# A new order of the work behind attention, softmax sums turned by transposes, and epsilon added on VectorE

**Trace summary.** How to read it: one execution, slowest core, us unless ns; L and a number is a source line. 1 busy time by engine, 2 the same in 40 slices (tenths; PEclk the granted TensorE clock), 3 DMA queues, 4 the chain that set the end, 5 groups by cost and what they waited for, 6 DMA issues and landing times.

```text
span 1481.3 us, 31418 instructions
## 1 busy us (share of the span) xinstructions
PE 1461.9 (99%) x12809; PEld 1268.7 (86%) x12809; DVE 1376.5 (93%) x1480; ACT 1160.6 (78%) x1189; POOL 196.9 (13%) x143
## 2 busy tenths in 40 slices
PE   8999999999999999999999999999999999999997
PEld 5688998888888898888889899888988889989874
DVE  8999999999999999999999999999999999999877
ACT  5787788877887877878778787787788877787884
POOL 7100110011100100001100011001110001000243
PEclk9999999999999999999999999999999999999999
DMA  1010222210222220122220222220222221132220
GB/s 49 1 7 4 16 8 9 10 7 11 8 9 11 9 15 4 7 11 8 16 9 3 9 9 16 9 9 4 15 9 9 10 8 5 5 60 10 9 9 29
DMA packets 19360, 17.30 MB, mean 12 GB/s; under 512 B 9936, under 2 KB 15568, under 8 KB 19216
## 3 DMA queue, kind: packets, MB, share of 16 engines
q1 hardware_dynamic: 19216, 15.28, 19.8%
HBM read 5.71 MB, written 1.05 MB: 5 GB/s over the span
## 4 chain that ended last, share of the span: by engine, by line
PE 95%; DVE 3%; issue 1%; POOL 1%; ACT 0%; DMA 0%; DVEq 0%; ACTq 0%; POOLq 0%
PE ps L856 47%; PE ps L815 32%; PE ps L898 8%; PE ps L966 7%; DVE chunk_max L619 1%; DVE chunk_max L761 1%; DVE xn L586 0%; POOL rstd L327 0%; DVE stats L575 0%; PE ps L823 0%; POOL var_eps L324 0%; DMA x_first<-in_x_dram 0%; DVE x_sb L703 0%; DVE xn L736 0%; DVE attn L688 0%
## 5 line engine op out<-in xcount | busy, mean ns | idle before, releaser
L643 DVE TENSOR_TENSOR probs_lo<-probs,probs_hi 128x1024 fp32r<-128x1024 f32 x512 | 647.2, 1264 | 66.1 <-ACT probs_hi L447 54.9
L440 ACT ACTIVATE probs<-ps 128x1024 f32<-128x1024 f32 x512 | 526.2, 1028 | 231.8 <-PE ps L815 231.8
L619 DVE TENSOR_REDUCE chunk_max<-ps 128x2 f32<-128x1024 f32 x496 | 603.1, 1217 | 1.9 <-PE ps L898 1.8
L447 ACT CAST probs_hi<-probs 128x1024 fp32r<-128x1024 f32 x512 | 538.8, 1052 | 16.3
L815 PE MATMUL ps<-staged 64*128 64x512 f32 x3072 | 476.7, 402 | 0.9 <-ACT probs L440 0.9
L856 PE MATMUL ps<-probs_hi,values_hi 64*128 64x512 f32 x2040 | 455.1, 404 | 0.5 <-ACT numer L539 0.4
L856 PE MATMUL ps<-probs_hi,values_lo 64*65 64x512 f32 x2040 | 441.4, 390 | 0.0
L856 PE MATMUL ps<-probs_lo,values_hi 64*128 64x512 f32 x2040 | 441.2, 389 | 0.0
L815 PEld LDWEIGHTS ps<-staged 64*128 64x128 f32 x3072 | 320.6, 185 | 45.0 <-issue 10.4
L856 PEld LDWEIGHTS ps<-probs_lo,values_hi 64*128 64x128 f32 x2040 | 231.3, 184 | 58.3
L856 PEld LDWEIGHTS ps<-probs_hi,values_hi 64*128 64x128 f32 x2040 | 230.5, 184 | 24.2 <-issue 5.4
(11 more groups left out here) (107 smaller groups left out, 509.4 us busy)
## 6 DMA issues: line engine op xcount, KB each, us to landing
recip<-recip SPq DMA_DIRECT2D x31, 256.0 KB, 11.1
wp<-in_w_pair_dram SPq DMA_DIRECT2D x8, 257.0 KB, 2.7
x_first<-in_x_dram SPq DMA_DIRECT2D x4, 256.0 KB, 3.4
out_dram<-xn SPq DMA_DIRECT2D x4, 256.0 KB, 2.3
ffn<-in_w_ffn_dram SPq DMA_DIRECT2D x1, 832.0 KB, 12.9
wo<-in_w_out_dram SPq DMA_DIRECT2D x8, 64.0 KB, 1.8
max_rows<-minus_max SPq DMA_DIRECT2D x32, 4.0 KB
sums<-numer SPq DMA_DIRECT2D x31, 4.0 KB, 2.0
```

Source lines behind the costliest of these rows:

```text
L440: nc.scalar.activation(probs[:, g % 2, :].rearrange("p (b c) -> p b c", c=CH), ps[:, SC:SC + 2, :], ACT.Exp, scale=SCALE).then_inc(probs_r ...
L447: nc.scalar.copy(probs_hi[:, g % 4, :], probs[:, g % 2, :]).then_inc(hi_ready, 1)
L619: nc.vector.tensor_reduce(chunk_max[:, k % 2, :, t, c], ps[:, a:a + 2, :], AX.X, ALU.max).then_inc(aux_free, 2)
L643: nc.vector.tensor_tensor(probs_lo[:, g % 4, :], probs[:, g % 2, :], probs_hi[:, g % 4, :].bitcast(F32), ALU.subtract).then_inc(lo_ready, 1)
```

**Old kernel.**

| what | us |
|---|---|
| median of three runs | 1483.72 |
| the profiled execution, its own time | 1483.09 |
| its span in the trace | 1481.3 |
| PE busy | 1461.9 (99%) |
| DVE busy | 1376.5 (93%) |
| ACT busy | 1160.6 (78%) |
| POOL busy | 196.9 (13%) |
| granted TensorE clock, share of full | 0.999 |
| first instruction of the stage list (ACT copy of the numerators, L546) | starts at 1446.95 |
| last DVE instruction (L736, y of chunk 3) | 1477.90, takes 0.69 |

**Reference program.**

```
x  = input, 2048 tokens x 128, f32
a  = LN(x);  q, k, v = split(a @ W.T + b), 16 heads of 64
o  = softmax(q k.T / 8) v, per head, over all 2048 tokens
x  = x + LN(o @ out_w.T + out_b)
z  = LN(x)
f, i, g = sigmoid(z @ wf.T + c0 @ uf.T + bf), sigmoid(... wi, ui, bi), tanh(... wc, uc, bc)
c  = f * c0 + i * g          # one step, c0 = in_c
y  = x + LN(tanh(z @ wo.T + c @ uo.T + bo))
LN(x) = (x - mean) / sqrt(var + 1e-5)
```

**Change tried.** The scaling z_norm of chunk 2 leaves the last attention round and comes behind the copy of the numerators. All numbers of `after` are new, so each engine's stages have a new order: on PE, gate_i of chunk 1 runs ahead of "sums"; on DVE, c 3 comes ahead of h_norm 1, h_moments 2 ahead of y 1, and shift 3 after c 3; on ACT, x1 of chunk 3 comes last. Epsilon is added by DVE right behind the statistics in all layer norms, 16 times in the kernel, and POOL keeps the power alone. The eight products with a 1x1 identity that turn the sums become eight transposes.

```diff
--- before.py
+++ after.py
@@ -61,21 +61,22 @@
     in_rounds = {21: (("attn_moments", 0),), 22: (("x1_shifted", 0), ("z_moments", 0)), 23: (("z_norm", 0),),
                  24: (("attn_moments", 1),), 25: (("x1_shifted", 1), ("z_moments", 1)), 26: (("z_norm", 1),),
                  27: (("bias_rows", 0),), 29: (("attn_moments", 2),),
-                 30: (("x1_shifted", 2), ("z_moments", 2), ("shift", 2)), 31: (("z_norm", 2),)}
+                 30: (("x1_shifted", 2), ("z_moments", 2), ("shift", 2))}
 
 
 
     after = (
-        (("gate_i", 0), ("gate_g", 24), ("gate_f", 32), ("h_z", 50), ("mix", 61), ("c", 68), ("h", 88),
-         ("h_moments", 108), ("h_rstd", 122), ("h_norm", 139), ("y", 150)),
-        (("gate_g", 41), ("gate_i", 70), ("mix", 101), ("gate_f", 106), ("h_z", 123), ("c", 132), ("h", 145),
-         ("h_moments", 164), ("h_rstd", 178), ("h_norm", 192), ("y", 211)),
-        (("x1", 20), ("zT", 62), ("z_copy", 69), ("gate_i", 79), ("gate_f", 98), ("gate_g", 115), ("mix", 157),
-         ("h_z", 173), ("c", 176), ("h", 194), ("h_moments", 218), ("h_rstd", 232), ("h_norm", 247), ("y", 258)),
-        (("numerators", -5), ("sums", 9), ("out", 15), ("recips", 16), ("attn", 25), ("attn_moments", 49),
-         ("attn_rstd", 63), ("x1_shifted", 77), ("shift", 88), ("z_moments", 89), ("z_rstd", 102), ("z_norm", 121),
-         ("x1", 133), ("zT", 136), ("z_copy", 144), ("gate_g", 155), ("gate_i", 164), ("mix", 184), ("gate_f", 185),
-         ("c", 203), ("h_z", 204), ("h", 216), ("h_moments", 235), ("h_rstd", 248), ("h_norm", 265), ("y", 276)))
+        (("gate_i", 29), ("gate_g", 38), ("gate_f", 55), ("h_z", 64), ("mix", 66), ("c", 74), ("h", 92),
+         ("h_moments", 114), ("h_rstd", 129), ("h_norm", 146), ("y", 157)),
+        (("gate_i", 0), ("gate_f", 47), ("gate_g", 77), ("mix", 108), ("h_z", 120), ("c", 139), ("h", 148),
+         ("h_moments", 171), ("h_rstd", 186), ("h_norm", 205), ("y", 231)),
+        (("z_norm", 10), ("x1", 15), ("zT", 86), ("z_copy", 88), ("gate_g", 103), ("gate_i", 111), ("gate_f", 133),
+         ("mix", 164), ("c", 184), ("h_z", 185), ("h", 199), ("h_moments", 218), ("h_rstd", 233), ("h_norm", 255),
+         ("y", 266)),
+        (("numerators", -5), ("sums", 9), ("out", 19), ("recips", 21), ("attn", 31), ("attn_moments", 53),
+         ("attn_rstd", 67), ("x1_shifted", 83), ("z_moments", 94), ("z_rstd", 109), ("z_norm", 127), ("zT", 142),
+         ("z_copy", 145), ("gate_g", 159), ("gate_i", 168), ("gate_f", 176), ("mix", 191), ("c", 198), ("shift", 202),
+         ("h_z", 209), ("h", 222), ("x1", 240), ("h_moments", 242), ("h_rstd", 257), ("h_norm", 273), ("y", 284)))
 
     def tail(self):
         items = [(at, c, stage) for c, stages in enumerate(self.after) for stage, at in stages]
@@ -319,10 +320,7 @@
         @block.gpsimd
         def _(pool):
             def rstd_of(kind, c):
-                of, to = (attn_moments, attn_rstd) if kind == ALN else (moments, rstd)
-                pool.wait_ge(moments_ready[kind], c + 1)
-                nc.gpsimd.tensor_scalar(var_eps[:, 4 * c:4 * c + 4], of[:, 4 * c:4 * c + 4, 1], EPS, None,
-                                        ALU.add).then_inc(var_ready[kind], 1)
+                to = attn_rstd if kind == ALN else rstd
                 pool.wait_ge(var_ready[kind], c + 1)
                 nc.gpsimd.tensor_tensor(to[:, 4 * c:4 * c + 4], var_eps[:, 4 * c:4 * c + 4], minus_half[:, :],
                                         ALU.pow).then_inc(rstd_ready[kind], 1)
@@ -578,6 +576,9 @@
                 for j in range(4):
                     ins = nc.vector.bn_aggr(to[:, 4 * c + j, :], stats[:, 4 * c + j, :])
                 ins.then_inc(moments_ready[kind], 1)
+                ve.wait_ge(moments_ready[kind], c + 1)
+                nc.vector.tensor_scalar(var_eps[:, 4 * c:4 * c + 4], to[:, 4 * c:4 * c + 4, 1], EPS, None,
+                                        ALU.add).then_inc(var_ready[kind], 1)
 
             def normalise(kind, c, dst, src):
                 ve.wait_ge(rstd_ready[kind], c + 1)
@@ -1058,9 +1059,9 @@
                     pe.wait_ge(last_numer, 2)
                     for j in range(4):
                         for e in range(2):
-                            ins = nc.tensor.matmul(ps[:, SUMS, 2 * j + e:2 * j + e + 1],
-                                                   numer[DH:DH + 1, e * CH + j * P:e * CH + (j + 1) * P],
-                                                   ident[DH:DH + 1, DH:DH + 1], start=True, stop=True)
+                            ins = nc.tensor.transpose(ps[:, SUMS, 2 * j + e:2 * j + e + 1],
+                                                      numer[DH:DH + 1, e * CH + j * P:e * CH + (j + 1) * P],
+                                                      ident[DH:DH + 1, DH:DH + 1])
                     ins.then_inc(sums_full, 1)
                 elif stage == "out":
```

**Forecast.** The prediction took DVE, almost never idle in the last 34 us once chunk 3's projection is there, as the bound. 1.26 + 1.8 - 1.2 + 0.1 = 1.96 us won, from 1483.72 to 1481.8 us, range 1480.4 to 1483.4.

**Outcome.** The kernel needs nearly the same time, 0.17% less.

The kernel after the change takes 1480.66 us (median of 17 runs, 1479.79 to 1482.68) against 1483.44 us for the kernel before, timed beside it. The ratio is 0.9983 with a 95% interval of 0.9976 to 0.9989: 0.17% less (0.19% by the medians), clear of no change, and not told apart from the 0.2% line, which lies inside the interval.

What follows compares the result with a forecast made beforehand.

Steps and rivals of the forecast that it cites:

- The early start: Behind attention, chunk 3: projection starts near 1449.45 instead of 1450.71, attn near 1450.75 instead of 1452.01, 1.26 us earlier.
- What starts the projection: Chunk 3's projection waited for DVE's copy of the numerators, not the sums; with copy first, z_norm fits while PE turns sums.
- The waits: DVE behind attn of chunk 3: two long waits for POOL's power, 1.00 and 1.24 us; 1.8 of 2.24 us won.
- The work: DVE behind attention: six added epsilons, each 0.13 us plus waiting for statistics, taken as 0.2 us; 1.2 us added.
- The start of the kernel: Four epsilons at the start about repay themselves, as does a shorter chain to the first transposes; 0.1 us won.
- The way to the other side: Last attention rounds: epsilons delay DVE's rounding, late ACT gates move waits; 1.8 us lost, 1485.5 us; slower by over 0.2%: 0.05.

**Why the prediction was right, and which terms were off.**

The main cause of the 0.17% is the early start of chunk 3. From the last copy of the numerators on ACT to the scaling of the projected chunk ("attn") the kernel took 4.37 us before and 2.62 us after, 1.75 of the 2.95 us won behind attention; DVE's waits, less the added work, give the other 1.20 us. The early start takes two parts of the change together. The copy of the numerators on DVE now stands ahead of the scaling z_norm of chunk 2, and the sums are turned by eight transposes in 0.65 us where products took 1.94 us. With the transposes alone put into the kernel before, that stretch was 4.32 us and the time 1483.12 us, ratio 0.9999. With the new order alone put into it, products and POOL's epsilon kept, the stretch was 3.92 us. With z_norm alone put back ahead of the copy it was 4.19 us, and the time 1482.40 us against 1480.66 us. With the products alone put back it was 3.91 us, and the time 1482.53 us. So the transposes alone won 0.05 us of the stretch, the order alone 0.45 us, and the two together 1.75 us: most of each part's gain is hidden behind the other's until both are there.

Point by point:

- **What starts the projection.** The prediction said that in the kernel before the projection waited for the copy on DVE and not for the sums, and that with the copy first it would follow the sums. That is what the runs show: before, the projection was released by the copy, 0.38 us after the products had ended; with the copy first and the products kept, it started 1.87 us after the first product with no wait for DVE. The prediction also had the scaling z_norm of chunk 2 fit in while PE turns the sums. It runs longer than that, from 1448.17 to 1449.29 us, but is through before the projection lets attn start at 1449.75 us, so it costs nothing.
- **The early start, put at 1.26 us, was 1.75 us.** This is the term that was most off. Eight transposes were put at 1.0 us, from four transposes of a full 128x128 tile that took 0.60 us. Turning one row into a column is cheaper: 0.65 us for eight, and the projection began 0.58 us after the first, where 1.06 us were reckoned. That is 0.48 us of the 0.49 us missing.
- **What the products cost against the transposes.** They took 1.94 us in 16 matmuls against 0.65 us in 8, three times as long. The Trainium skill, page "TensorE: Matmul & The Clock Gate", section "Terms", gives trn2's transpose mode as 4x faster for FP32; this trace agrees in direction, with a factor of 3.0 for these short rows.
- **The waits, put at 1.8 us won, were 2.02 us.** The two long waits of DVE, 1.00 and 1.24 us, are both gone in the kernel after. All the time that DVE stands idle from attn to the last result fell from 2.86 to 0.84 us. The 1.8 us were most of 2.24 us by a guess and not worked out, so that they came near is in part luck; the wait of 1.24 us was itself 0.93 us in another run with the same code from attn on.
- **The work, put at 1.2 us lost, was 0.82 us.** In the same stretch DVE was busy 23.72 us before and 24.54 us after. An epsilon took 0.17 us, not 0.13 us. Set against the kernel with the same order and epsilon on POOL, the operation behind an aggregation started 0.19 to 0.21 us later in four places; in the two others it is a scaling that without the epsilon starts only when its power is there, 0.03 us behind POOL, and it started 0.06 and 0.08 us later. Waits and work together give the 1.20 us won behind attn.
- **Which part removes the waits was left open, and the runs show that the parts stand in for each other.** From attn to the last result the kernel before took 26.58 us. With epsilon on DVE and the old order it took 25.56 us, with the new order and epsilon on POOL 24.87 and 25.66 us in two kernels that share this part, with both 25.38 us (25.38 and 25.39 us in the two others that have both). Once the new order is there (c of chunk 3 ahead of the scaling h_norm of chunk 1), epsilon on DVE takes 1.09 or 0.30 us more of idle time away, by which of the two kernels it is set against, and adds 0.81 us of work: 0.28 us won or 0.51 us lost. With epsilon back on POOL the kernel took 1480.35 us, ratio 0.9979 (0.9969 to 0.9988), against 0.9983 (0.9976 to 0.9989) for the whole change. These runs do not tell whether that is a gain or a loss.
- **The start of the kernel, put at 0.1 us won, gave 0.06 us.** The first transposes began 3.34 us after the first statistics before and 3.28 us after. When attention begins, near 39 us, that 0.06 us is still there, counted from the first statistics, which began 0.11 us later in the trace of the kernel after. Whether it reaches the end cannot be seen over the scatter.
- **The way to the other side** was epsilons in the last attention rounds that hold up the rounding on DVE, and gates that come late on ACT, so that waits only move. The four kernels with epsilon on DVE reached the last copy of the numerators at 1447.13, 1447.75, 1448.73 and 1448.44 us, those with it on POOL at 1447.64, 1448.65, 1447.82 and 1448.01 us: means of 1448.01 and 1448.03 us. Nothing was held up that could be seen over this scatter. The late gates came, but small: in both kernels with the new order and epsilon on POOL, DVE waited 0.33 or 0.34 us for ACT ahead of c of chunk 0; in the kernel after, 0.12 us stand idle there.

The sum was 1.96 us won; the medians of 17 runs each differ by 2.78 us, the stretches by 2.95 us. Start and waits were put too small, by 0.49 and 0.22 us, and the work too large, by 0.38 us, all the same way. The time lies 1.1 us under the predicted 1481.8 us: 0.8 us because more was won, and 0.3 us because the kernel before, timed beside it, took 1483.44 us and not 1483.72 us. The measured time is near the lower end of the stated range, 1480.4 to 1483.4 us.

**What to carry to other kernels.**

Where two engines must both finish before a third can go on, look up by how much each is late: here PE had waited only 0.38 us beyond the sums, so speeding up either side alone gave 0.05 or 0.45 us, and the pair 1.75 us. In an engine's list, put what releases another engine ahead of what only that engine needs, above all ahead of an item that itself has to wait. When a reorder and a shorter dependency chain both aim at the same wait, do not add up their gains; try the one that adds no work first.

**What the runs showed of the hardware.**

Behind attention a 128x4 epsilon on POOL took 0.23 us while DVE ran statistics, a scaling or nothing, 0.57 to 0.64 us when it was through behind one DVE operation of about 0.7 us with two tensors in SBUF, and 1.24 us when it was through only behind a second. The timeline of the kernel before, DVE and POOL, shows the last case:

```profile
1467.38 0.72 DVE L726 SCALAR_TENSOR_TENSOR attn<-probs,vec,values_full 128x512 f32<-128x512 f32 x1
1467.55 1.24 POOL L324 TENSOR_SCALAR var_eps<-moments 128x4 f32<-128x4 f32 x1 [3.92 <-DVE moments L579]
1468.01 0.69 DVE L717 TENSOR_TENSOR values_full<-values_full,heads_out 128x512 f32<-128x512 f32 x1
```

The kernel before with the transposes alone has the same lines and the other outcome:

```profile
1467.50 0.72 DVE L726 SCALAR_TENSOR_TENSOR attn<-probs,vec,values_full 128x512 f32<-128x512 f32 x1
1467.67 0.63 POOL L324 TENSOR_SCALAR var_eps<-moments 128x4 f32<-128x4 f32 x1 [3.92 <-DVE moments L579]
1468.14 0.68 DVE L717 TENSOR_TENSOR values_full<-values_full,heads_out 128x512 f32<-128x512 f32 x1
```

POOL starts 0.17 us after the first DVE operation in both, and its instruction ends 0.08 to 0.09 us behind the end of a DVE operation in both: above behind the second (1468.79 us on POOL, 1468.70 us on DVE), below behind the first (1468.30 and 1468.22 us). Above, POOL had begun 0.46 us before the second DVE operation and still ended behind it; why it does so in one run and not in the other stays open. The same code thus costs DVE a wait of 1.24 or 0.93 us for POOL; in the two kernels with the new order and epsilon on POOL the same instruction made 0.86 us of wait or none. The Trainium skill, page "SBUF — State Buffer", section "Who interferes with whom", says that a DVE instruction with two SBUF inputs contends with a GpSimd instruction that reads SBUF, and calls the ports that they share an exclusive lock. These lines agree: each time POOL is through just behind a DVE operation. No run here took this contention away by itself. With epsilon on DVE the scatter was not seen: in all four kernels that have it, the power behind h_moments 1 took 1.45 us.
